# A fused transformer kernel: query, key, value and gate projections of the retention layer, and the mixer's projections, laid out in full and half row tiles

## The edit

In retention the 192 input rows are held as one full block of 128 for each of the two sequences and one block with the remaining 64 rows of both, one sequence in the lower and one in the upper half of the partitions. Each projection is full products for both sequences, then remainders for both, in the two row halves. For queries and keys the remainders stand directly behind their full products; gates and values follow. The weights of queries and keys are reordered so that a block holds the first or the second halves of two heads: a turn is then two products over two heads on VectorE, with one shared buffer for the sine products, and a subtraction and an addition on GpSimd. Scores of two heads are made in the two row halves, the mask takes two heads at once, two masked buffers replace six, the gate has two buffers, and normalising the input and the heads goes to ScalarE. The order of TensorE's work in a group is rewritten, and a group's last heads are finished in the next group.

In the mixer the double projections make the third block of both outputs with one full matmul for each sequence and three pairs of row halves; the halves of that block are evicted apart, and one wait stands inside the last pair. The third projection keeps its form. In attention, values, projection and transposes use other banks (2, 6 and 7), the transposes of the next-but-one group move from unit 4 to unit 5, and the waits for evictions move to the start of a later unit.

The diff, cut to its core. The lines that it takes out stand in the kernel above and are not repeated here; the weights' packing and the new numbers of the waits are left out.

```diff
+            def rotary_sum(g, par, p, w):
+                n = 2 * NCH * g + 2 * p + w
+                pool.wait_ge(s_rot, 2 * n + 2)
+                for c, op in ((0, ALU.subtract), (1, ALU.add)):
+                    x = qk[w][(par + p) % 2][:, :, c, :]
+                    pool.tensor_tensor(x, x, sins[:, :, 1 - c, :], op).then_inc(s_radd, 1)
...
+            def rotary(g, par, p, w):
+                n = 2 * NCH * g + 2 * p + w
+                src = banks[:, 2 * (1 - w):2 * (1 - w) + 2, :].rearrange("p b (c t) -> p (b c) t", c=2)
                 dve.wait_ge(s_qkp, n + 1)
+                if not isinstance(g, int) or n >= 4:
+                    dve.wait_ge(s_sp, 2 * (NCH * g + p) - 2)
+                wait(dve, s_radd, 2 * n)
                 def tab(x):
+                    return x.rearrange("p (o t) -> p o t", o=1).broadcast_to((P, 2 * GB, S))
+                for dst, table in ((qk[w][(par + p) % 2], rot_cos[w]), (sins, rot_sin[w])):
+                    dve.tensor_tensor(dst.rearrange("p b c t -> p (b c) t"), src, tab(table), ALU.mult).then_inc(s_rot, 1)
...
+            def apply_mask(g, par, p, b):
+                pair = NCH * g + p
+                dve.wait_ge(s_sp, 2 * pair + b + 1)
+                if not isinstance(g, int) or pair >= 2:
+                    dve.wait_ge(s_pv, pair - 1)
+                dve.tensor_tensor(pm[(par + p) % 2][:, b, :, :], banks[:, 6:8, 0:MW], mask[:, 2 * p:2 * p + 2, :],
+                                  ALU.mult).then_inc(s_pm, 1)
...
+            def pieces(a, n):
+                lower, upper = slice(0, DV), slice(DV, P)
+                first, second = (lower, upper)[n], (upper, lower)[n]
+                return ((slice(0, P), slice(0, P), slice(0, 2), 0, banks[:, a:a + 2, n * S:(n + 1) * S]),
+                        (lower, first, slice(2, 3), 1, banks[first, a + 2:a + 3, 0:S]),
+                        (upper, second, slice(2, 3), 1, banks[second, a + 2:a + 3, S:2 * S]))
...
+                    for r, rs, blk_, k, src in pieces(a, 0):
+                        act.activation(upad[r, blk_, TAPS - 1:], src, ACT.Identity, bias=col(j // NG, V_BU + k, rs),
+                                       scale=1.0).then_inc(s_uve, 1)
...
+            def keep_values(g, i):
+                act.wait_ge(s_vgp, 4 * g + 3 + i)
+                for b in range(GB):
+                    act.activation(vt[:, 2 * b + i, :], banks[:, 4 + b, 0:HV], ACT.Identity).then_inc(s_vge, 1)
...
+                if prev:
+                    act.wait_ge(s_gn, GN_STEPS * (g - 1) + GN_VAR + 3)
+                    if not isinstance(g, int) or g >= 2:
+                        act.wait_ge(s_rop, g - 1)
+                    for c in range(NCH):
+                        for b in range(GB):
+                            n = 2 * c + b
+                            act.activation(ng[:, c, b * S:(b + 1) * S], oT[:, c, b * S:(b + 1) * S], ACT.Identity,
...
+            def two_projections(a, w, x, s_tile, count):
+                for n in range(2):
                     for b in range(2):
+                        pe.matmul(banks[:, a + b, n * S:(n + 1) * S], w[:, n * P:(n + 1) * P], x[:, b, :],
                                   start=n == 0, stop=False)
+                for b in range(2):
+                    pe.matmul(banks[:, a + 2, b * S:(b + 1) * S], w[:, (2 + b) * P:(3 + b) * P], x[:, b, :],
+                              start=b == 0, stop=False)
+                places = [[(a + 2, 0, 6), (a, 0, 4), (a, 1, 5)], [(a + 1, 0, 4), (a + 1, 1, 5), (a + 2, 1, 6)]]
+                for n in range(3):
                     for b in range(2):
+                        bank, half, blk_ = places[b][n]
                         r = slice(b * DV, (b + 1) * DV)
+                        if (n, b) == (2, 1):
+                            pe.wait_ge(s_tile, count)
+                        last = (bank, half) in ((a, 1), (a + 1, 1), (a + 2, 1))
+                        ins = pe.matmul(banks[:, bank, half * S:(half + 1) * S], w[r, blk_ * P:(blk_ + 1) * P], x[r, 2, :],
+                                        start=False, stop=last)
+                        if (n, b) == (0, 0):
+                            ins.then_inc(s_tile, 1)
+                return ins
...
+            def upper(b):
+                return slice(b * DV, (b + 1) * DV)
+            def qk_main(g, p, w):
+                n = 2 * NCH * g + 2 * p + w
+                wait(pe, s_rot, 2 * (n - 1) if not isinstance(g, int) or n >= 2 else 0)
+                for c in range(2):
+                    m = (2 * p + c) * P
+                    for b in range(GB):
+                        pe.matmul(banks[:, 2 * (1 - w) + b, c * S:(c + 1) * S], (wq, wk)[w][:, 0, m:m + P], hTt[:, b, :],
+                                  start=c == 0, stop=False)
+            def qk_tail(p, w):
+                for c in range(2):
+                    m = (2 * p + c) * P
+                    for b in range(GB):
+                        ins = pe.matmul(banks[:, 2 * (1 - w) + b, c * S:(c + 1) * S], (wq, wk)[w][upper(b), 1, m:m + P],
+                                        hTt[upper(b), 2, :], start=False, stop=c == 1)
+                ins.then_inc(s_qkp, 1)
+            def gate_main(chunks):
+                for n, c in enumerate(chunks):
+                    for b in range(GB):
+                        pe.matmul(banks[:, 4 + b, n * S:(n + 1) * S], wg[:, 0, c * P:(c + 1) * P], hTt[:, b, :],
+                                  start=n == 0, stop=False)
+            def gate_tail(chunks):
+                for n, c in enumerate(chunks):
+                    for b in range(GB):
+                        ins = pe.matmul(banks[:, 4 + b, n * S:(n + 1) * S], wg[upper(b), 1, c * P:(c + 1) * P],
+                                        hTt[upper(b), 2, :], start=False, stop=n == len(chunks) - 1)
+                ins.then_inc(s_vgp, 1)
+            def value_main(i):
                 for b in range(GB):
+                    pe.matmul(banks[:, 4 + b, 0:HV], hTt[:, b, i * P:(i + 1) * P], wv[:, 0, :], start=True, stop=False)
+            def value_tail(i):
+                for b in range(GB):
+                    ins = pe.matmul(banks[:, 4 + b, 0:HV], hTt[upper(b), 2, i * P:(i + 1) * P], wv[upper(b), 1, :],
+                                    start=False, stop=True)
+                ins.then_inc(s_vgp, 1)
+            def scores(g, par, p, b):
+                pair = NCH * g + p
+                q, k = (qk[w][(par + p) % 2][:, b, :, :] for w in range(2))
+                pe.wait_ge(s_radd, 4 * (pair + 1))
+                wait(pe, s_pm, 2 * pair + b)
+                for lo, hi, at in ((0, S, 0), (P, S, S)):
+                    for c in range(2):
+                        for r in range(2):
+                            ins = pe.matmul(banks[:, 6 + r, at:at + hi - lo], k[upper(r), c, lo:lo + P], q[upper(r), c, lo:hi],
+                                            start=(lo, c) == (0, 0), stop=(lo, c) == (P, 1))
+                ins.then_inc(s_sp, 1)
...
+            def retention_tails(q):
+                pe.wait_ge(s_xn, (q + 1) * GT)
+                for i in range(2):
+                    for b in range(2):
+                        ins = pe.matmul(banks[upper(b), 1, i * P:(i + 1) * P], xn[:, 2 * b + i, P:D], ident[:, :],
+                                        start=i == 0, stop=i == 1)
+                ins.then_inc(s_tr, 1)
+            def retention_transposes():
+                for i in range(GT):
+                    ins = pe.transpose(banks[:, 0, i * P:(i + 1) * P], xn[:, i, 0:P], ident[:, :])
+                ins.then_inc(s_tr, 1)
+            def ret(g, par, cur, prev):
+                other = 1 - par
+                if prev:
+                    pv(g - 1, other, 1, 5)
                 if cur:
                     pe.wait_ge(s_hT, 2 * (NT + g) + 2)
+                    qk_main(g, 0, 0)
+                    qk_tail(0, 0)
+                    if prev:
+                        pe.wait_ge(s_oT, NCH * (g - 1) + 2)
+                    gate_main((0, 1))
+                    gate_tail((0, 1))
+                if prev:
+                    if not isinstance(g, int) or g >= 2:
+                        pe.wait_ge(s_rres, 2 * (g - 1))
+                    scores(g - 1, other, 2, 0)
+                if cur:
+                    qk_main(g, 0, 1)
+                    qk_tail(0, 1)
+                    pe.wait_ge(s_vge, 7 * g + 2)
+                    gate_main((2,))
+                    gate_tail((2,))
+                if prev:
+                    scores(g - 1, other, 2, 1)
+                if cur:
+                    qk_main(g, 1, 0)
+                    qk_tail(1, 0)
+                    scores(g, par, 0, 0)
+                    pe.wait_ge(s_vge, 7 * g + 3)
+                if prev:
+                    wait(pe, s_oT, NCH * (g - 1) + 1)
+                    pv(g - 1, other, 2, 4)
+                if cur:
+                    qk_main(g, 1, 1)
+                    qk_tail(1, 1)
```

(73 more changed lines are left out.)

426 lines of the change are left out of this document (183 added, 243 removed).

## What the kernel has to compute

```python
# mixer, one of 4 layers; D = 192
uv = h @ Wi.T + bi
u, v = (uv[..., :D], uv[..., D:])
uc = _dwconv_causal(u, cw, cb)
delta = jax.nn.softplus(uc @ wd.T + bd_)
Bm = uc @ wB.T + bB_
Cm = uc @ wC.T + bC_
y = _selective_scan(uc, delta, Bm, Cm)
y = y * jax.nn.sigmoid(v)
x = x + (y @ wo.T + bo)
...
# retention: H = 6 heads, DQK = 128, DV = 64
Q = (x @ Wq).reshape(B, T, H, DQK)
K = (x @ Wk).reshape(B, T, H, DQK)
V = (x @ Wv).reshape(B, T, H, DV)
Q = _xpos(Q, 1.0)     # [x1*cos - x2*sin, x1*sin + x2*cos], x1 and x2 the halves of a head
K = _xpos(K, -1.0)
scores = jnp.einsum('bihd,bjhd->bhij', Q, K) * DQK ** (-0.5)
scores = scores * _decay_mask(T)[None]
out = jnp.einsum('bhij,bjhv->bihv', scores, V)
...               # group normalisation of every head
gate = jax.nn.silu(x @ Wg)
return normed * gate @ Wo
```

## The kernel as it stood

| | us |
|---|---|
| median of 3 runs | 1915.09 |
| lowest and highest | 1898.18, 1917.26 |
| profiled execution, own time | 1908.57 |
| profiled execution, span | 1906.8 |

### One profiled run, no edit

One profiled execution on the slowest core, in us unless ns is written; L12 is line 12 of the kernel. 1 busy time (PEld: TensorE's weight loads), 2 busy tenths in 40 slices (PEclk: granted clock), 3 DMA queues, 4 the chain that ended last, 5 costly groups with the idle time before them and its releaser, 6 DMA issues.

```text
span 1906.8 us, 30775 instructions
## 1 busy us (share of the span) xinstructions
PE 1664.4 (87%) x10780; PEld 1097.3 (58%) x10780; DVE 1044.6 (55%) x2412; ACT 621.1 (33%) x1292; POOL 329.9 (17%) x268
## 2 busy tenths in 40 slices
PE   3999999999999999999995787566688888879998
PEld 2777777777775555555554543224455555554766
DVE  3666666666656788888885641112345555544210
ACT  3455555555542111111112431001144444443230
POOL 6311111111112333333331110000100000001110
PEclk9999999999999999999996778887689999988999
DMA  9200000000000000000002009995033000000001
GB/s 251 46 1 29 0 0 28 0 10 19 0 1 17 1 1 0 0 0 0 0 1 100 1 1 391 415 416 214 17 86 111 18 17 22 20 7 3 17 24 26
DMA packets 39031, 110.01 MB, mean 58 GB/s; under 512 B 8467, under 2 KB 17651, under 8 KB 38771
## 3 DMA queue, kind: packets, MB, share of 16 engines
q1 hardware_dynamic: 35123, 104.38, 15.4%
q0 software_dynamic: 1536, 3.15, 0.9%
q10 hardware_dynamic: 2304, 1.57, 0.3%
HBM read 97.99 MB, written 4.72 MB: 54 GB/s over the span
## 4 chain that ended last, share of the span: by engine, by line
PE 59%; issue 26%; POOL 6%; DVE 6%; ACT 2%; SPq 1%; DMA 0%; POOLq 0%; ACTq 0%; DVEq 0%
PE banks L1613 8%; PE banks L1577 8%; PE banks L1578 7%; PE banks L1621 5%; POOL arena L693 5%; PE banks L1626 4%; PE banks L1616 4%; PE banks L2042 3%; PE banks L1931 3%; DVE w_arena L1112 2%; PE banks L1914 2%; PE banks L1586 2%; PE banks L1941 2%; PE banks L1604 2%; PE banks L1591 1%
## 5 line engine op out<-in xcount | busy, mean ns | idle before, releaser
L1577 PE MATMUL banks<-hT,w_arena 96*128 96x512 f32 (+1 forms) x400 | 213.9, 617 | 10.2 <-ACT arena L1364 6.6
L1578 PE MATMUL banks<-hT,w_arena 96*128 96x512 f32 (+1 forms) x400 | 206.1, 597 | 0.0
L693 POOL TENSOR_TENSOR arena<-arena 128x512 f32<-128x512 f32 x96 | 121.9, 1270 | 297.5 <-DVE arena L876 297.5
L1112 DVE TENSOR_REDUCE w_arena<-banks 128x8 f32<-128x2048 f32 x48 | 110.1, 2293 | 90.6 <-PE banks L1914 90.6
L1484 ACT ACTIVATE arena<-banks 128x512 f32<-128x512 f32 x192 | 99.1, 602 | 142.1 <-PE banks L1931 142.1
L429 POOL TENSOR_TENSOR rstd<-vare,mhalf 128x4 f32<-128x4 f32 x64 | 65.3, 1020 | 415.9 <-DVE vare L425 413.2
L876 DVE TENSOR_TENSOR arena<-banks,w_arena 64x512 f32<-64x512 f32 x192 | 132.2, 688 | 6.0
L1578 PEld LDWEIGHTS banks<-hT,w_arena 96*128 96x128 f32 (+1 forms) x400 | 75.1, 188 | 100.5 <-issue 100.5
L680 POOL TENSOR_TENSOR X<-X,w_arena (+1 forms) x32 | 58.2, 1819 | 401.0 <-ACT xn L1341 401.0
L1577 PEld LDWEIGHTS banks<-hT,w_arena 96*128 96x128 f32 (+1 forms) x400 | 68.7, 188 | 85.9 <-issue 41.2
L811 DVE SCALAR_TENSOR_TENSOR arena<-arena,w_arena 128x512 f32<-128x512 f32 x192 | 105.9, 623 | 0.0
(11 more groups left out here) (272 smaller groups left out, 3231.0 us busy)
## 6 DMA issues: line engine op xcount, KB each, us to landing
fc_of_four_slots<-in_fc SPq DMA_DIRECT2D x24, 768.0 KB, 16.1
fc_of_four_slots<-in_fc SPq DMA_DIRECT2D x32, 576.0 KB, 15.4
w_arena<-in_fc SPq DMA_DIRECT2D x24, 768.0 KB, 16.3
w_arena<-in_fc SPq DMA_DIRECT2D x32, 576.0 KB, 15.7
arena<-w_arena SPq DMA_DIRECT2D x192, 32.0 KB, 2.0
w_arena<-in_wzbc SPq DMA_DIRECT2D x4, 672.0 KB, 4.1
fc_of_four_slots<-in_atom_in SPq DMA_DIRECT2D x3, 768.0 KB, 11.5
fc_of_four_slots<-in_atom_out SPq DMA_DIRECT2D x4, 576.0 KB, 13.6
```

Source lines behind the costliest of these rows:

```text
L693: pool.tensor_tensor(qk[w][h % 2], qk[w][h % 2], swp[w], ALU.add).then_inc(s_radd, 1)
L1112: dve.reduce_max(nmax.rearrange("p m (i r) -> p i m r", i=HQ)[:, :, :, 0], banks[:, 0:HQ, :].rearrange("p i (m n) -> p i m n", m=2), AX_X, ...
L1577: pe.matmul(o, w(0), x(0), start=True, stop=False)
L1578: return pe.matmul(o, w(1), x(1), start=False, stop=True)
```

## Measured

Change in run time: -4.6%.

| | before | after |
|---|---|---|
| median of 4 runs, us | 1911.92 | 1823.24 |
| lowest and highest, us | 1898.18, 1917.26 | 1814.54, 1828.80 |
| span of the profiled execution, us | 1906.8 | 1821.2 |

The ratio of after to before is 0.9539, with a 95% interval of 0.9493 to 0.9585: 89 us less.

The account below looks back on a forecast made before the run. TensorE was taken to bound the mixer and retention, so fewer passes should show nearly in full. Savings of 28 us (mixer), 48 (retention) and 6 (attention) sum to 82 us, giving 1833 us, range 1795 to 1876.

Parts of the forecast that it names:

- 28 us for the mixer: Mixer: 64 double projections each save one 0.55 us pair, 35 us, less 7 us for a wait and ScalarE's extra evictions.
- 48 for retention: Retention: projections' work falls by a quarter; 6 us a group net, over eight groups, makes 48 us.
- 6 for attention: Attention: waits for values, projection and hidden rows move behind other work, recovering 6 us of TensorE's idle time.
- The bound: Mixer and retention: TensorE sets the time, so fewer TensorE passes should show nearly in full.
- the allowance for evictions: Mixer: 7 us taken off for the wait inside the last pair and ScalarE's five more small evictions a step.
- 9 us a group less: Retention projections: a quarter of some 250 us, spread over seven groups, saves 9 us a group before give-backs.
- the 250 us of the forecast: Retention: all projections in seven groups take 265 us, some 250 without overlap.
- a cost of narrower matmuls and score pairs: Retention: narrower matmuls and the score pairs give back some 2 us a group.
- 55 idle us in 400: Attention: TensorE idles 55 of 400 us, of which the prediction took 6 us as gain.
- The way to the other side: Retention: shared sine buffer stalls scores, 10 us more a group, about 1920 us; within 1% at 0.05, slower at 0.02.
- The edges of the stages: From 40 slices of 47.7 us: mixer to about 525 us, retention to about 985, attention between 1400 and 1800.

## Review

### Why the prediction was right, and where two of its terms were not

The kernel went from 1911.9 to 1823.2 us, 89 us less, and 1833 was forecast. The sum of 28 us for the mixer, 48 for retention and 6 for attention is 82 and near the measured 89, but two of the three terms were off, in opposite directions, so part of that nearness is luck.

**The bound was right.** TensorE bounded the mixer and retention, and fewer matmul passes showed. The mixer was the clean case: the prediction priced one pair of half-tile matmuls at 0.55 us, 64 of them at 35 us, and took off 7 us for a new wait and more evictions. With the mixer's part alone the kernel took 1882.9 us in place of 1911.9, 29 less. In its trace the mixer's output products spread over 32.1 us less, in that of the full change over 33.8; the allowance for evictions was not needed, as TensorE has no gap in 432 us while ScalarE is busy 328. The price was near for a reason that the prediction did not have: the halves of a double projection take 0.59 us less (2.08 to 1.49), of which the pair is 0.42, and some 0.15 is a change from row halves to column halves that went with it.

**Retention was mis-sized: 48 us forecast, 26 between the traces before and after, 36 as what is left of the total when the other two parts are taken off.** The step that failed is the one from 9 us a group less, 2 of them given back for narrower matmuls and 1 for waits, to 6 us in each of eight groups. At equal clock a group's period fell by 4.4 us, from 51.7 to 47.3, and its projections by 5.1, from 31.7 to 26.6. First, the projections' time was taken from mean durations, which overlap between neighbouring matmuls; by their starts a 512-column product takes 0.857 us, and the projections alone 30.9 us a group, not the 35.7 behind the 250 us of the forecast. A quarter of that is 7.7 us, and another 0.8 us around waits and changes of tile in the old order went away too. Second, the work in half tiles is not free to enter: each change between full and half row tiles costs 0.2 us, and remainders directly behind their full products make 20 changes a group, 4 us, of which 3.4 lie within the projections. The forecast had no term for them. What it did have, a cost of narrower matmuls and score pairs, did not come: 256 columns take half the time of 512, and the scores of a group take 8.4 us in place of 8.5. With 12 changes more and the same matmuls TensorE was busy 2.39 us longer a group, the kernel took 1846.2 us, and retention 19.7 us more; with 8 fewer it was busy 1.3 us less. The Trainium skill states in "TensorEngine Tiling (Array Packing)", section Key Properties, that changing the tiling mode, and not just the tile, drains TensorE. The traces agree, with 0.2 us for one change. Third, the waits of a group grew by 0.4 us only, from 1.9 to 2.3, but they are now gathered in one of 1.74 us for the product of norm and gate and one of 0.6, and behind two of the longer waits the granted clock fell: two groups of six have a mean of 0.97 and took 1.1 to 1.4 us longer. Before, none did. With the value sums put into that wait the kernel took 1811.2 us, 12 less, and retention 14.0 less.

**Eight times one group was not the stage.** A group's last heads are now finished in the next group, so work moved from the stage's start to its end. From the mixer's last output product to retention's first it took 98.8 us before and 88.1 after, 10.7 less; the six periods took 24.0 us less; from the seventh output product to the last start of the eighth it took 22.8 us before and 31.2 after, 8.4 more, with TensorE idle 7.64 us ahead of the last one (6.53 before). The prediction had no term for this end.

**Attention was mis-sized the other way: 6 us forecast, 24 measured with its part alone.** The prediction saw 55 idle us in 400 and took a ninth of them. A group's period fell from 42.3 to 38.1 us with the same 36.1 to 36.3 us of TensorE work: all of the gain is idle time. Values and projection shared banks with the shifted scores, so TensorE waited for their eviction each time, 0.65 to 0.84 us; in bank 2 and with later waits they don't hold it up. That is 2.3 us a group, as what is left of 4.2 and not as a run of its own. The transposes in the next unit lose two waits and fill the one for the maxima; with them put back the period rose by 1.9 us and the kernel took 1840.1 us, in part because of a stop of 4.42 us, with 8.3 us in all in its group, which is not theirs and whose cause is open.

**The main cause of the outcome** is thus threefold and about equal: one half-tile pair and one change of tile less in each of 64 mixer projections (29 us), retention's projections in 1.5 passes in place of two, less what the 20 changes of tile in each group cost (26 to 36 us), and attention's evictions and transposes off TensorE's path (24 us).

**The way to the other side did not come.** It had the one sine buffer make VectorE and GpSimd alternate and stall the scores. VectorE's products of a block take 2.44 us and GpSimd's sums 2.5, near what was put there (2.6, though four times 689 ns is 2.8, and 2.5), but six blocks fit in a period of 47 us. In the whole stage VectorE waited for a sum once, 1.3 us, and the scores' matmuls once, 0.3 us.

The edges of the stages, read off the slices as 525 us for the mixer's end and 985 us for retention's, were early: the last output products start at 587.0 and 1018.5 us. No term of the sum rests on them.

### What to carry to other kernels

A projection with 192 rows in one full pass and half a pass is worth a quarter of its time on paper and was 5.1 of 31.7 us here; count the changes between full and half row tiles in the order of issue, at 0.2 us each here, also those that an edit takes away, and price matmuls by the distance of their starts, not by their mean duration. Idle time of the bounding engine is a term of its own: ask of every wait whether it stands there only because of a shared bank or because of the place of its producer, since in attention all of a 10% gain was such waits. A wait of 1.74 us came with 1.1 to 1.7 us more here where the granted clock fell behind it, and a gain elsewhere can be lost to that.

### What the runs showed of the hardware

- The two instructions behind each change between 128-row and 64-row tiles start 0.31 us after their forerunners in place of 0.21. From row halves (64*128) to column halves (128*64) it is 0.31 and 0.26 us. Two 64-row halves start 6 to 7 ns apart, so a pair costs one matmul.
- The granted clock fell behind some waits of 1.74 us and not behind others. Of six periods of retention, two are at 0.97 in the changed kernel (47.3 us at full clock), four at 0.96 with eight changes of tile fewer (46.2 us at full clock), four at 0.97 with twelve more (49.3 us), and none where the wait was cut to 0.29 us. In the 2.74 us behind such a fall the granted clock was 0.50 in the changed kernel, the level of 1.2 GHz. What decides which wait it is stays open.
- VectorE's product of norm and gate over 1536 columns took 1.76 us before, on its own, and 2.14 to 2.19 in seven groups after, where it runs beside GpSimd's last sum; in the eighth, with no sum beside it, it took 1.76 again. The sum beside it took 2.78 us, the other eleven of a group 1.26 to 1.28. The Trainium skill's "GPSIMD Engine Reference", section Specifications, lists GpSimd's SBUF interfaces as shared with VectorE, with contention when a VectorE instruction has two SBUF inputs. This product has two, and these durations agree with it.
